# Seven row transfers of an attention step, each held for one of TensorE's seven results of that step

**Profile.** One profiled execution on the slowest core, in us unless ns is written; L12 is line 12 of the kernel. 1 busy time (PEld: TensorE's weight loads), 2 busy tenths in 40 slices (PEclk: granted clock), 3 DMA queues, 4 the chain that ended last, 5 costly groups with the idle time before them and its releaser, 6 DMA issues.

```text
span 513.0 us, 13490 instructions
## 1 busy us (share of the span) xinstructions
PE 502.2 (98%) x3949; PEld 429.5 (84%) x3949; DVE 364.9 (71%) x1199; ACT 285.9 (56%) x719; POOL 278.5 (54%) x462
## 2 busy tenths in 40 slices
PE   7999999999999999999999999999999999999997
PEld 6999999999998888888878887887777777887886
DVE  4567888899886847725476767666576667459997
ACT  5777777777777455234666666566665664210110
POOL 2000588888888888870266676666666657600000
PEclk9999999999999999999999999999999999999999
DMA  6476577767655229724466666565666663299996
GB/s 207 131 216 187 184 251 220 235 213 219 209 163 170 99 97 228 223 88 118 123 194 185 187 184 189 179 198 175 185 174 205 179 184 117 104 357 376 331 369 205
DMA packets 65957, 100.78 MB, mean 196 GB/s; under 512 B 9856, under 2 KB 52864, under 8 KB 65792
## 3 DMA queue, kind: packets, MB, share of 16 engines
q1 hardware_dynamic: 48976, 60.56, 40.1%
q0 software_dynamic: 12672, 35.41, 19.1%
q10 hardware_dynamic: 4240, 3.97, 2.4%
HBM read 55.92 MB, written 43.97 MB: 195 GB/s over the span
## 4 chain that ended last, share of the span: by engine, by line
PE 76%; SPq 10%; issue 4%; DMA 3%; DVE 3%; ACT 2%; POOL 1%; POOLq 0%; ACTq 0%; DVEq 0%
PE bank L806 31%; PE bank L1100 9%; PE bank L850 7%; PE bank L1128 6%; SPq L416 5%; PE bank L981 3%; PE bank L1096 3%; PE bank L1012 3%; SPq L408 3%; PE bank L1049 3%; PE bank L998 3%; PE bank L1125 2%; SPq L418 2%; PE bank L863 1%; PE bank L840 1%
## 5 line engine op out<-in xcount | busy, mean ns | idle before, releaser
L513 POOL DMA_INDIRECT returned<-arena,back x136 | 130.7, 961 | 88.6 <-DVE back L1628 50.8
L480 POOL DMA_INDIRECT sent<-rows,slot x128 | 129.2, 1009 | 79.5 <-issue 79.0
L1100 PE MATMUL bank<-w_gu,arena 128*128 x416 | 83.6, 338 | 0.2
L1100 PEld LDWEIGHTS bank<-w_gu,arena 128*128 128x128 f32 x416 | 65.8, 190 | 0.7 <-issue 0.4
L737 ACT ACTIVATE arena<-bank 128x192 f32<-128x192 f32 x68 | 22.3, 328 | 71.2 <-PE bank L1128 59.2
L1579 DVE TENSOR_TENSOR arena<-bank,arena 128x192 f32<-128x192 f32 x68 | 24.2, 356 | 52.5 <-ACT arena L737 51.7
L1596 DVE TENSOR_SCALAR arena<-bank,back_to 128x256 f32<-128x256 f32 x136 | 59.0, 475 | 1.9 <-DMA returned<-arena,back 1.4
L539 ACT ACTIVATE act_t<-bank 128x512 f32<-128x512 f32 x24 | 14.4, 599 | 75.9 <-PE bank L806 75.9
L710 ACT COPY hnt<-w_gu 128x384 f32 x128 | 55.7, 509 | 0.0
L806 PE MATMUL bank<-w_hi_all,att_split 128*128 128x256 f32 x256 | 48.7, 292 | 0.0
L806 PE MATMUL bank<-hnt_rounded,ws_hi 128*128 128x512 f32 x160 | 48.4, 396 | 0.0
(11 more groups left out here) (216 smaller groups left out, 1075.6 us busy)
## 6 DMA issues: line engine op xcount, KB each, us to landing
arena<-returned SPq DMA_DIRECT2D x16, 1024.0 KB, 6.8
loaded<-sent SPq DMA_DIRECT2D x104, 134.0 KB
w_gu<-w_gate_up SPq DMA_DIRECT2D x32, 192.0 KB
sent<-rows SPq DMA_DIRECT2D x4, 1072.0 KB, 6.3
loaded<-sent SPq DMA_DIRECT2D x128, 33.5 KB
resid<-x SPq DMA_DIRECT2D x16, 256.0 KB, 3.5
att_plain<-ctx_t SPq DMA_DIRECT2D x16, 256.0 KB, 4.2
out<-resid ACTq DMA_DIRECT2D x7, 512.0 KB, 4.7
```

What stands on the lines that cost most here:

```text
L480: pool.indirect_dma_start(out=sent, out_offset=bass.IndirectOffsetOnAxis(ap=slot[:, 2 * b + j, k:k + 1], axis=0), in_=rows[:, u, j, :], in ...
L513: pool.indirect_dma_start(out=returned, out_offset=bass.IndirectOffsetOnAxis(ap=back[:, t:t + 1], axis=0), in_=down_e[u][:, s, :], in_offs ...
L1100: last = pe.matmul(view[:, s, :], rows_t[:, s, c, :], w_gu[:, c, bass.ds(e[s - 2 + len(e)], 1), :] .rearrange("p e f -> p (e f)"), start=( ...
```

**Starting point.**

- median of 3 runs: 517.06 us (512.04, 517.06, 518.92)
- profiled execution: 515.18 us, its span 513.0 us
- TensorE (PE) busy: 502.2 us, 98%
- VectorE (DVE) busy: 364.9 us, 71%
- ScalarE (ACT) busy: 285.9 us, 56%
- GpSimd (POOL) busy: 278.5 us, 54%
- chain that ended last: PE 76%, SyncE's queue 10%
- 128 transfers to `sent`: 129.2 us busy, 1009 ns each, 79.5 us idle before them, 51.9 us of that ahead of the first
- granted TensorE clock: full in every slice

**Computes.**

```python
x = x + _L0_xattn_ref(_layernorm(x), mask, ctx_2048, ctx_2048, wq, wk, wv, wo)
x = x + _L0_ffn_ref(_layernorm(x), router_weight, w_gate, w_up, w_down, sw_gate, sw_up, sw_down, sgate_w)

def _L0_xattn_ref(x, mask, k_cache, v_cache, wq, wk, wv, wo):
    q, k_new, v_new = x @ wq.T, x @ wk.T, x @ wv.T          # as einsums, 256 wide
    k, v = concatenate([k_cache, k_new]), concatenate([v_cache, v_new])
    return softmax(q @ k.T / 16) @ v @ wo.T                 # 64 sequences of 64 tokens

def _L0_ffn_ref(x, ...):                                    # 4,096 tokens, 32 experts, top 4
    probs = softmax(x @ router_weight.T)
    topv, topi = top_k(probs, 4)
    topv = topv / sum(topv)
    combine = zeros.at[arange(T)[:, None], topi].add(topv)
    act = silu(x @ w_gate[e]) * (x @ w_up[e])               # per expert e, 96 wide
    out = einsum('te,etf,efh->th', combine, act, w_down)
    shared = silu(x @ sw_gate) * (x @ sw_up) @ sw_down      # 512 wide
    return out + sigmoid(x @ sgate_w) * shared
```

**Patch.** GpSimd's loop waits, ahead of each transfer of the steps before the end of attention (n < blocks, 16), for one of TensorE's results of step n: turns 0 to 6 wait for c, q, k, v, the transposes, the scores and the output. The short clears (`breathe(1)`) that followed turns 0, 3 and 5 are gone in all steps up to n = 16, where nothing is waited for in their place. The clears of the later steps stay.

```diff
+            def until_made(n, turn):
+
+                made, late = (("c_psum", 0), ("q_psum", -1), ("k_psum", -1), ("v_psum", -1),
+                              ("xnt_psum", -2), ("scores_psum", -1), ("o_psum", 0))[turn]
+                wait(pool, made, min(n - late, blocks))
+
             for n in range(-2, blocks + 4):
                 for turn in range(SENT_A_STEP):
                     if may_send(n - 6 if turn < 4 else n - 5):
+                        if n < blocks:
+                            until_made(n, turn)
                         send()
                         if n > blocks:
                             breathe(3)
-                        elif turn in (0, 3, 5):
-                            breathe(1)
             while sent_now[0] < len(sends):
                 send()
                 breathe(3)
```

**Predicted.** The prediction took TensorE to bound attention and the expert stage. A stall of about 5 us for the first expert tiles, added to 517.06 us, gave 522.0 us, range 516 to 527.

**Outcome.** Change in run time: +1.4%.

The change made the kernel slower: 523.71 us (median of 10 runs, 520.41 to 526.13) against 516.45 us (10 runs, 512.04 to 518.92), a ratio of 1.0144 with a 95% interval of 1.0105 to 1.0183. That is about 7.3 us; the forecast was 5 us, 522.0 us in a range of 516 to 527.

A forecast was written before the change was run, and what follows sets the result against it.

The forecast's parts named there:

- Nothing to win in attention: In attention TensorE's steps follow without a gap every 9.6 us and no transfer ends a wait: nothing to win.
- The short clears cost nothing: In GpSimd's loop, a transfer follows the one before by about 1.27 us with or without a clear; removal gains nothing.
- The lateness of the tail: After attention, transfer 81 moves from 162.11 to about 168.1 us, the last from 226.97 to about 233.0 us.
- The first tiles' slack: At first expert tiles, pair 1 landed at 235.5 to 236.0, now near 241.8 us; TensorE stands about 5 us.
- The clock: At TensorE's stall, one long enough to lower its clock would cost more than counted; no size was given.
- No gift back from the expert stage: In the expert stage, bound by TensorE, none of the stall of about 5 us is given back.

**Why the prediction was right in direction and path, and short by 2 us.**

**The cause.** The kernel lost 7.3 us (523.71 against 516.45 us, ratio 1.0144 with an interval of 1.0105 to 1.0183) because the waits let GpSimd come out of attention some 6 us late, and TensorE feels most of that lateness. SyncE loads no expert tile before all 128 transfers have landed, and TensorE had the first tiles less than 2 us before it wanted them (an estimate, worked out below). This is shown by putting the lateness alone into the kernel before: with one wait that held transfer 81 from about 162 to 168.3 us, and nothing changed in attention, the kernel took 523.15 us against 517.36, ratio 1.0133 (1.0063 to 1.0202; four runs, from 520.26 to 525.94). And with all seven waits kept but each moved to the result of one step earlier, so that they hold nothing, it took 517.55 us against 517.36, ratio 1.0017 (0.998 to 1.0055).

**Nothing to win in attention: right.** The prediction said that TensorE runs there without a gap and waits for no transfer. The pieces of step 15 have the same lengths after the change (4.39, 1.50, 1.02 and 0.86 us).

**The short clears cost nothing: right.** Without them alone, the kernel took 517.27 us against 517.36. A transfer follows the one before it by 1.27 us with a clear between them or without.

**The lateness of the tail: right in size, one step off in place.** The prediction counted 73 transfers by the end of step 15, the 73rd at 157.9 us, transfer 81 at 168.1 and the last at 233.0. The trace has 157.68, 167.80 and 233.16. The prediction had transfer 70 held by the v product of step 15. It was not held: the last transfer that waited was 63, for the v product of step 14. That one took 1.81 us and not 0.96, and attention stood 0.6 us earlier than before, so transfer 70 found its v product made (153.38 us by the chain, start of the transfer 153.89). Held as predicted, the 73rd would have come at about 157.5 us by my estimate (v at 153.38, 0.3 from a v product to the transfer it held, as at transfer 49, and 3 x 1.27), so the two ways give nearly the same time. GpSimd, at 1.27 us a transfer and then 1.37 with three clears after each, has no speed in reserve to make it up.

**The first tiles' slack: the arrival right, by two errors that cancel.** Pair 1 was expected near 241.8 us and was taken up at 241.89; the point where TensorE used it before is 236.50. So the stall is 5.4 us by the chain, where the prediction had about 5. But the first load was expected at 236.5 us and came at 237.65, mostly because the last transfer took 1.89 us and not 0.97. And the slack was larger than the prediction's 0.5 to 1.0 us: in the five executions in which TensorE waited for pair 1 it took it up 4.2 to 4.4 us after the first load, which puts it at about 234.8 to 235.0 us before (230.54 plus that, an estimate), some 1.6 us ahead of its use. The near agreement of the stall is luck in that much. The Trainium skill, in "DMA: Bandwidth & Descriptors", section "Anatomy of one DMA — SWDGE (gpsimd) path", puts a fixed cost of about 2 us on each transfer that GpSimd issues, most of it the confirmation of the write. This trace shows the whole transfer, its data included: 2.4 to 4.2 us from issue to landing, median 3.0, and 3.40 for the last one, which stands in the chain between that transfer's start and the first load. What part of it is confirmation no run here shows.

**The clock: the term that was missing.** The prediction set the clock's cost aside ("would cost more than I count") and put nothing for it in the sum; this is the step that failed. TensorE stood 4.60 and 0.69 us for tiles, its granted clock went from full (2.4 GHz) to 0.50 (1.2 GHz), and the last eight products of the shared sum took 3.56 us instead of 1.81: 1.75 us. With 5.4 us until the tiles are there, 1.75 of slow products and 0.1 of slower transposes, TensorE is at the third pair of expert tiles 7.25 us later (248.70 against 241.45), and in this execution nothing between there and the end gives it back. (In the profiled executions the spans differ by 9.0 us: TensorE waited 3.7 us for tile loads from 250 us on, against 1.4 before. That part varies from one execution to another. With the waits one step earlier it was 3.0 us at an unchanged time, and with the tail alone held it was none.) The Trainium skill, in "TensorE: Matmul & The Clock Gate", section "What's actually happening", says of the clock that "the default state is throttled, and activity releases the throttle"; the trace agrees, with 0.50 after the stall and full clock again from about 246 us. The split between stall and clock is read from the trace. Idle transposes put into the stall, meant to hold the clock, filled only 2.35 us of it; TensorE stood 3.25 us more and the clock fell as before (524.92 us, ratio 1.0124). So no run took the clock's part away alone.

**No gift back from the expert stage: right within the variation of the executions, and not the whole of it.** A smaller hold, of 4 us, moved the third pair by 3.8 us and the time by 3.5 (521.27 against 517.3 us, ratio 1.0067, 1.0037 to 1.0097). From the third pair to the last tiles' transposes the kernel before took 186.0 us in its profiled execution and the kernel after 187.7. With the tail alone held it was 183.2 us: that execution, the fastest of its four, came to the third pair 7.6 us late and ended 4.9 us late, so some of the lateness was made up there. But with the clears of the tail taken out of the changed kernel, the third pair came only 2.8 us late and the kernel still lost about 5 (522.28 us, ratio 1.0102, 1.0057 to 1.0147). There the same stretch took 193.0 us, and TensorE waited 7.8 us for tile loads inside the expert loop, against 1.4 before. It is the one kernel here where TensorE reached the third pair 9.1 us after the first load; in the others' profiled executions it was 10.8 to 12.3 us. A shorter lead of the loads would explain it, as would slower loads in that execution. What it is stays open.

**What to carry to other kernels.**

Pacing a side engine by the critical engine's results can make it late, and an engine with no speed in reserve stays as late as its last wait that held (6 us here). Count how many items are out at the end of the paced stage, and follow that lateness to the next point that waits for all of them, before asking what the pacing does locally. If such waits are wanted, a wait on the result of one step earlier keeps their order and held nothing here. And where a new stall of some microseconds on TensorE is forecast, add what the products right behind it cost at the lower clock (1.75 us here).

**What the runs showed of the hardware.**

- Short waits can be enough to bring the clock down. With the tail held for 4 us, waits of 0.91 and 1.14 us around four transposes brought the granted clock to 0.50 (eight products in 3.28 us). In the changed kernel without the clears of the tail, waits of 1.02 and 0.83 us at the same place left it at 1.00 (1.96 us), and so did an idle time of 1.22 us in the kernel before. What decides between the two was not tried.
- GpSimd's indirect transfers do not all take the same time. Most take 0.96 us, single ones up to 1.9 in every kernel here, the kernel before included (1.89). In the kernel after, the last of the 128 was such a one, and its 0.9 us went into the start of the loads.
- In the kernel before, with no wait that held, seven transfers took just one step of TensorE: transfers 49, 56 and 63 start at 118.84, 128.46 and 138.07 us, 9.6 us apart. Seven times 1.27 are 8.9 us; the rest is that three of each seven are stretched:

```profile
132.28 1.11 POOL L480 DMA_INDIRECT sent<-rows,slot  x1 [0.17 <-issue]
133.69 1.12 POOL L480 DMA_INDIRECT sent<-rows,slot  x1 [0.30 <-issue]
...
135.12 1.38 POOL L480 DMA_INDIRECT sent<-rows,slot  x1 [0.17 <-issue]
136.81 0.96 POOL L480 DMA_INDIRECT sent<-rows,slot  x1 [0.30 <-issue]
```

These are rows of GpSimd's timeline before. The stretches add up to 0.7 us in this step. Without the short clears two such spans were 9.1 and 9.6 us. What causes the stretches was not tried.
